# Reordering the queues of ScalarE, VectorE, GpSimd and the loads in a pipelined window-attention kernel

### What is the reference?

```python
# x: (8192, 9, 9, 64) f32
x = x + conv(group_norm(x), ...)          # group_norm: 32 groups of 2 channels over the 81 pixels

def conv(x, w_qkv, pos, w1, b1, ln_g, ln_b, w2, b2):
    qkv = einsum('bhwc,oc->bhwo', x, w_qkv)            # 3 * 64 outputs
    # 16 windows of 3x3 pixels, stride 2; 4 heads of 16 channels
    q, k, v = to_heads(windows(qkv))
    attn = softmax(einsum('bhwid,bhwjd->bhwij', q, k) * 16 ** -0.5 + bias(pos))
    out = einsum('bhwij,bhwjd->bhwid', attn, v)
    canvas = overlap_add(out)                          # back to 9x9x64
    h1 = einsum('bhwc,oc->bhwo', canvas, w1) + b1      # 32 channels
    h1 = gelu(layer_norm(h1) * ln_g + ln_b)
    return einsum('bhwc,oc->bhwo', h1, w2) + b2
```

### Which lines change?

On the queue of the loads, the residual is loaded and v stored ahead of the next x. GpSimd takes the layer norm's power ahead of the first half's weights, and adds b2 without waiting for the second half's scores. ScalarE copies q and the second quarter's turned weights ahead of the first half's exponentials. VectorE's iteration is put in another order: the second half's values are spread after the group statistics, the first half's at the very end, and the inversion of the first half and both y sums are moved.

```diff
--- before.py
+++ after.py
@@ -288,12 +288,12 @@
             def iteration(i, par):
                 if runs(i, par, LAG_SCORE):
                     get_v(i, par)
+                if runs(i, par, LAG_HID):
+                    load_res(i, par, LAG_HID)
+                if runs(i, par, LAG_PROJ):
+                    put_v(i, par, 0)
                 if runs(i, par, -1):
                     load_x(i, par, -1)
-                if runs(i, par, LAG_PROJ):
-                    put_v(i, par, 0)
-                if runs(i, par, LAG_HID):
-                    load_res(i, par, LAG_HID)
                 if runs(i, par, LAG_AV + 1):
                     get_o(i, par, LAG_AV + 1)
                 if runs(i, par, LAG_PROJ):
@@ -350,8 +350,6 @@
             def add_b2(i, par):
                 q = (par - LAG_HID) % 2
 
-                if runs(i, par, LAG_SCORE):
-                    pool.wait_ge(scored[1], steps(i, par, LAG_SCORE))
                 pool.wait_ge(xres_in[q], landed(i, par, LAG_HID, 2))
                 xr = view(xres[q], 0, PX, 0, (C, IMGS), (1, C))
                 nc.gpsimd.tensor_tensor(xr, xr, view(b2_row, 0, PX, 0, (0, IMGS), (1, C)), ALU.add).then_inc(biased, 1)
@@ -359,10 +357,10 @@
             def iteration(i, par):
                 if runs(i, par, 0):
                     group_rstd(i, par, 0)
+                if runs(i, par, LAG_HID):
+                    pixel_rstd(i, par)
                 if runs(i, par, LAG_SCORE):
                     weigh(i, par, 0)
-                if runs(i, par, LAG_HID):
-                    pixel_rstd(i, par)
                 if runs(i, par, LAG_HID):
                     add_b2(i, par)
                 if runs(i, par, 0):
@@ -459,14 +457,14 @@
                     copy_v(i, par, 0)
                 if runs(i, par, LAG_HID):
                     copy_hid(i, par)
-                if runs(i, par, LAG_SCORE):
-                    exponential(i, par, 0)
                 if runs(i, par, LAG_AV):
                     copy_av(i, par, LAG_AV, 0)
                 if runs(i, par, LAG_PROJ):
                     copy_q(i, par, 0)
                 if runs(i, par, LAG_AV):
                     copy_w(i, par, 1)
+                if runs(i, par, LAG_SCORE):
+                    exponential(i, par, 0)
                 if runs(i, par, LAG_PROJ):
                     copy_k(i, par, 0)
                 if runs(i, par, LAG_AV):
@@ -609,37 +607,36 @@
                                         ALU.add).then_inc(y_added[u], 1)
 
             def iteration(i, par):
-                if runs(i, par, LAG_AV):
-                    widen_v(i, par, LAG_AV, 1)
                 if runs(i, par, LAG_SCORE):
                     shift(i, par, 0)
                 if runs(i, par, 0):
                     group_stats(i, par, 0)
+                if runs(i, par, LAG_AV):
+                    widen_v(i, par, LAG_AV, 1)
+                if runs(i, par, 0):
                     group_var(i, par, 0)
-                if runs(i, par, LAG_SCORE):
-                    invert(i, par, 0)
-                if runs(i, par, 0):
-                    normalise(i, par, 0)
                 if runs(i, par, LAG_OUT):
                     add_y(i, par, 0)
                 if runs(i, par, LAG_HID):
                     pixel_var(i, par)
+                if runs(i, par, 0):
+                    normalise(i, par, 0)
                 if runs(i, par, LAG_SCORE):
+                    invert(i, par, 0)
                     shift(i, par, 1)
                 if runs(i, par, 0):
                     group_stats(i, par, 1)
-                if runs(i, par, LAG_SCORE):
-                    widen_v(i, par, LAG_SCORE, 0)
-                if runs(i, par, 0):
                     group_var(i, par, 1)
                 if runs(i, par, LAG_SCORE):
                     invert(i, par, 1)
                 if runs(i, par, 0):
                     normalise(i, par, 1)
+                if runs(i, par, LAG_OUT):
+                    add_y(i, par, 1)
                 if runs(i, par, LAG_HID):
                     scale_hid(i, par)
-                if runs(i, par, LAG_OUT):
-                    add_y(i, par, 1)
+                if runs(i, par, LAG_SCORE):
+                    widen_v(i, par, LAG_SCORE, 0)
 
             whole(dve, iteration)
```

### Where does the old version spend its time?

The page is one execution under the profiler, slowest core; times in us unless marked ns, Lnnn a source line. Parts: engine busy times, 40 slices in busy tenths (PEclk is TensorE's granted clock), DMA queues, the critical chain, the costliest instruction groups (busy, mean ns, idle before and its releaser), DMA issues.

```text
span 10395.9 us, 476982 instructions
## 1 busy us (share of the span) xinstructions
PE 9644.4 (93%) x186368; PEld 7742.2 (74%) x186368; DVE 8578.1 (83%) x28705; ACT 7590.2 (73%) x14330; POOL 4840.3 (47%) x4115
## 2 busy tenths in 40 slices
PE   8999999999999999999999999999999999999998
PEld 6777777777777777777777777777777777777776
DVE  7888888888888888888888888888888888888887
ACT  6777777777777777777777777777777777777776
POOL 4444444444444444444444444444444444444444
PEclk9999999999999999999999999999999999999999
DMA  5666666666666666666666666666666666666666
GB/s 143 169 169 169 169 169 170 168 166 169 169 169 168 170 169 168 168 169 170 170 170 169 169 170 168 168 169 167 169 169 169 170 168 168 168 169 168 169 168 157
DMA packets 4215498, 1744.98 MB, mean 168 GB/s; under 512 B 3403680, under 2 KB 4149792, under 8 KB 4215456
## 3 DMA queue, kind: packets, MB, share of 16 engines
q1 hardware_dynamic: 3003040, 1442.28, 55.1%
q10 hardware_dynamic: 1212416, 302.12, 13.4%
HBM read 894.12 MB, written 660.60 MB: 150 GB/s over the span
## 4 chain that ended last, share of the span: by engine, by line
DVE 41%; PE 34%; ACT 12%; issue 12%; DVEq 0%; ACTq 0%; DMA 0%; SPq 0%; POOL 0%; POOLq 0%
DVE vd L593 14%; PE ps L726 8%; PE ps L739 6%; ACT qbd L384 6%; PE ps L686 5%; PE ps L701 5%; PE ps L676 4%; DVE prob L569 4%; DVE xn L556 4%; DVE top L564 4%; ACT L404 3%; DVE total L576 3%; PE ps L714 3%; DVE xres L608 3%; DVE gn_st L529 3%
## 5 line engine op out<-in xcount | busy, mean ns | idle before, releaser
L331 POOL TENSOR_TENSOR gn_rstd<-gn_var,minus_half 128x4 f32<-128x4 f32 x1024 | 1034.3, 1010 | 4167.5 <-DVE gn_var L548 4167.5
L726 PEld LDWEIGHTS ps<-turned,vd 128*64 128x64 f32 x65536 | 2080.7, 138 | 596.6 <-ACT turned L410 519.3
L593 DVE TENSOR_SCALAR vd<-vc,cst 128x512 f32<-128x512 f32 x4096 | 2367.7, 638 | 0.1
L726 PE MATMUL ps<-turned,vd 128*64 128x36 f32 x65536 | 2287.9, 227 | 3.7 <-ACT turned L410 3.7
L410 ACT ACTIVATE turned<-ps 64x288 f32<-64x288 f32 x4096 | 1729.5, 422 | 181.8 <-PE ps L714 135.1
L564 DVE TENSOR_REDUCE top<-ps 128x64 f32<-128x576 f32 x1024 | 770.3, 752 | 1154.0 <-PE ps L701 1153.9
L339 POOL TENSOR_TENSOR wgt<-prob,total 128x288 f32<-128x288 f32 x2048 | 1427.6, 719 | 423.9 <-DVE total L579 423.9
L357 POOL TENSOR_TENSOR xres<-xres,b_row 81x1024 f32<-81x1024 f32 x512 | 1208.8, 2361 | 817.6 <-DMA xres<-in_x 817.6
L686 PE MATMUL ps<-wv_s,xn 128*90 128x128 f32 x8192 | 1097.5, 277 | 221.7 <-DVE xres L608 221.4
L714 PE MATMUL ps<-cst,wgt 128*128 128x128 f32 x8192 | 1299.2, 280 | 0.0
L393 ACT ACTIVATE vnat<-ps 90x512 f32<-90x512 f32 x1024 | 606.8, 593 | 930.6 <-PE ps L686 915.9
(11 more groups left out here) (68 smaller groups left out, 14211.5 us busy)
## 6 DMA issues: line engine op xcount, KB each, us to landing
o_scr<-att ACTq DMA_DIRECT2D x2048, 144.0 KB, 3.7
canvas<-o_scr SPq DMA_DIRECT2D x512, 576.0 KB, 5.7
vc<-v_scr SPq DMA_DIRECT2D x4096, 60.0 KB, 2.2
v_scr<-vnat SPq DMA_DIRECT2D x1024, 180.0 KB, 3.4
kmask<-knat SPq DMA_DIRECT2D x4096, 45.0 KB, 4.3
xin<-in_x SPq DMA_DIRECT2D x512, 320.0 KB, 3.3
xres<-in_x SPq DMA_DIRECT2D x512, 320.0 KB
out_y<-xres SPq DMA_DIRECT2D x512, 320.0 KB, 3.1
```

Source lines behind the costliest of these rows:

```text
L593: ins = nc.vector.tensor_scalar(view(vd[j], 0, P, h * HD, (8 * C, 4), (C, 8), (1, HD)), view(vc[q], 0, P, j * 8 * HD, (IMGS * HD, 4), (HD, ...
L726: ins = nc.tensor.matmul(ps[64 * e:64 * e + 64, to:to + 36], vd[r // 2][:, at:at + C], view(turned[r], 0, P, ((k * 4 + a) * 2 + e) * 18, ( ...
```

### What were the times without the change?

| what | value |
|---|---|
| median of 3 runs | 10392.21 us (10383.31 to 10407.08) |
| the profiled execution: time, span | 10397.7 us, 10395.9 us |
| TensorE (PE) matmul busy | 9644.4 us (93%) |
| VectorE (DVE) busy | 8578.1 us (83%) |
| ScalarE (ACT) busy | 7590.2 us (73%) |
| GpSimd (POOL) busy | 4840.3 us (47%) |
| DMA, mean over the span | 168 GB/s |
| L593, spreading v, four operations: in one half, in the other (timeline) | 1.66 us, 3.33 us |
| L357, GpSimd adds b2, mean of one | 2361 ns |
| chain of waits that ended last | DVE 41%, PE 34%, ACT 12%, issue 12% |

### What was expected?

TensorE was taken to bound the kernel: with its three waits (690 us over the span) closed, its busy time of 9644 us plus some 60 us of remaining gaps gave about 9710 us, range 9630 to 9930.

### Did it help?

Faster: a run takes 7.8% less time than it did.

The changed kernel takes 9587.91 us (median of 4 runs, 9585.01 to 9589.06) against 10395.76 us before (4 runs beside it). The ratio is 0.9223, 95% interval 0.9207 to 0.9239: 808 us or 7.8% faster.

The account below looks back on a forecast made before the run.

Parts of the forecast that it names:

- What bounds the kernel and which gaps close: TensorE bounds the kernel, busy 9644 us of 10396; its waits for q's copy, the y sum and the normalised x close.
- three waits of TensorE: In 6000 us, 233 for q's copy, 130 for the y sum freeing v's bank, 36 for normalised x; 690 over the span.
- Left is TensorE's busy time, 9644 us, with some 60 us of gaps that remain: Last step of the sum: with the three waits closed, TensorE's unchanged busy time plus remaining gaps gives about 9710 us.
- VectorE has 2.23 us idle in front of the second maximum to absorb this: On VectorE, this idle time takes up the cost of the exponential, 2 us later, and the inversion behind it.
- the prediction's rival: Late exponential delays inversion and second maximum beyond VectorE's idle time; 1 us net a step, about 10,900 us; slower 0.04.
- b2's earlier addition: On GpSimd, reading the residual sooner lets b2 be added before the first half's values are spread; no separate size given.

### Why the prediction missed: the gaps were right, the floor was not

**The main cause.** TensorE bounded the kernel with up to three stops in each step of about 20.2 us, and the change removes all three. Between the starts of neighbouring groups of matmuls, the k projection came 0.93 us sooner, the v projection 0.58 us and the x transpose 0.19 us; a new wait for the masked k takes 0.17 us back. The first of these comes from ScalarE's copying q ahead of the exponential: the interval in front of the k projection is 0.50 us instead of 1.43 in every kernel that has this order. The other two come from VectorE's new order: with that alone the intervals in front of the v projections, both halves together, were 0.69 us instead of 1.25 and those in front of the x transposes 2.08 instead of 2.24. TensorE's idle time fell from 751.5 to 125.6 us of the span.

**What bounds the kernel and which gaps close: right.** The prediction added up three waits of TensorE, for q's copy, for the y sum and for the normalised x, 399 us in 6000 or 690 us over the span. All three are gone from the list of waits.

**The step that failed: "Left is TensorE's busy time, 9644 us, with some 60 us of gaps that remain".** Busy time was taken as a floor, the same before and after. For the same matmuls it fell by 184.7 us, to 9459.7. The gaps that remain were 125.6 us, not 60: the 60 us did remain, and the new wait for the masked k, which the prediction did not have, added some 67. So the sum was 185 us too high in one term and 66 us too low in the other; the difference, 119 us, is the miss but for rounding (9710 against 9588), and the range stopped 42 us above the result.

Why busy time shrinks is seen at one gap. In a running stream, the next group of matmuls starts before the end that the profile models for the one ahead; after a stop it can't. The variance matmuls and the k projection behind them, before:

```profile
5017.84 0.64 PE L747 MATMUL ps<-cst,hid_sq 128*108 128x4 f32 x6
...
5019.27 0.87 PE L676 MATMUL ps<-xn,wk_s 128*128 128x360 f32 x2 [0.79 <-ACT qbd L384]
```

From start to start this is 1.43 us, of which 0.79 is shown as idle. Afterwards the same two groups (L744, L673) are 0.50 us apart, with the first still 0.64 us long: 0.14 us of overlap has come back. The stop cost 0.93 us, and the list of waits showed 0.79. The x transpose and the v projection behind it show the same: 0.574 us gained between their starts, where the idle time was 0.433. Over the whole span nearly all of the 185 us is found this way. Counted as the busy time that a group's first matmul adds behind the group ahead of it, the v projections fell by 0.205 us a step (105 us), the k projections by 0.160 (82 us) and the x transposes by 0.028 (14 us), and the scores, in front of which the new wait stands, rose by 0.036 (18 us): 183 us in all, and no other place moved by more than 0.005 us a step. The Trainium skill, "TensorE: Matmul & The Clock Gate", section "Step-by-step: what each phase is for", says that the drain of one matmul overlaps the fill of the next; the 0.14 us of overlap between two groups agrees. The granted clock was 0.997 before and 0.999 after; even if TensorE was busy in all of the time at the lower level, that is at most some 20 us of the 185.

**"VectorE has 2.23 us idle in front of the second maximum to absorb this": right, but only with the rest of the change.** With the change the exponential's table load starts 2.10 us after the q matmul has ended (5019.29 - 5017.19); before it started 0.70 us ahead of that (5015.81 against 5016.51). With ScalarE's order alone and VectorE's old one, VectorE waited 2.95 us for the exponential in front of the inversion and the normalisation behind it, and the kernel took 10958 us, 551 us slower than before. This was the prediction's rival (the late exponential holds the inversion, about 10,900 us), and it is what happens where the inversion stands ahead of the normalisation. In the change it stands behind, and the idle time, shorter too because TensorE comes sooner, takes it up: 0.26 us is left of it.

**What the prediction left out: GpSimd's order.** It gave b2's earlier addition as the part of GpSimd that matters. The swap beside it is worth more. With all of the change but the layer norm's power (the variance to the power of -1/2, on GpSimd) behind the first half's weights, the kernel took 10030 us, 443 us slower: the weights wait for the late exponential, the power waits for them, and q's second copy on ScalarE for the power. The three parts don't add up: VectorE's order alone gave 332 us, GpSimd's and the loads' 143 us, ScalarE's cost 551 us, which makes a loss of 76 us, where all together gained 808.

**The spreading beside b2.** In the kernel before, the first of the four operations that spread the first half's values took 2145 ns beside b2's addition on GpSimd, where the median is 476 ns, and between 2000 and 8000 us 293 of 2381, nearly one a step, took over 600 ns; after the change the longest of 2584 in this stretch took 486 ns. Moving the spreading to the step's end avoids this even where b2 stays late, but then b2's addition meets another operation, the square of the group variance: with ScalarE's and VectorE's new orders and b2 late, it took 2.21 us on average in 271 of 615 cases, and with b2 early never more than 0.17. Which share of the gain is this and which the new place was not separated: with GpSimd and the loads alone changed, the overlap only got shorter (2.71 us for the four, from 3.33).

### What carries over to other kernels?

On a bound engine, price a stop by the time from the start of one group of instructions to the start of the next, against the same pair where it doesn't stop; the idle time shown is less than that, and busy time with stops in it is no floor. When an operation is moved later in one engine's queue, follow its result through every other queue: each in-order engine that waits for it holds back whatever stands behind that wait, and the place of the waiting operation there decides between a gain and a loss. Parts of such a reordering can be worthless or harmful one by one, so judge them together, or take one away from the whole.

### What did the runs show of the hardware?

A VectorE operation as small as 128x4 can take 2.34 us. The square of the group deviations, a tensor_tensor with both inputs in SBUF, has a median of 164 ns and a longest of 2362 ns (2000 to 8000 us) in the run with ScalarE's and VectorE's new orders, where it starts beside b2's addition on GpSimd; after the change, with b2 earlier, its longest is 165 ns. In the four kernels that have VectorE's new order and a late b2, 1903 of 4096 squares took over 300 ns, and every one of them started while b2's addition ran and ended 18 to 30 ns after it. The tensor_scalar that spreads v was held up beside b2 as well (2145 ns, median 476). The Trainium skill, "SBUF — State Buffer", section "Who interferes with whom", has both: a VectorE instruction with two SBUF inputs contends with a GpSimd instruction that reads SBUF, and so does one in a 2-port mode, where whoever issues first gets the shared port pair for the whole instruction and the other fully blocks. The trace agrees for the square: b2's addition starts at 5001.57 us and ends at 5003.91 (5001.57 + 2.34), and the square starts at 5001.59 and ends at 5003.93. Whether the spreading runs in a 2-port mode, no run here shows.
